# Expert rows added by the indirect DMA into two DRAM sums per token, instead of stored apart and summed by VectorE

### What is the reference?

```python
x = x + xattn(layernorm(x), ctx_1024, Wq1, ..., Wout, bout)      # 8 heads of 64, two directions
h = layernorm(x)
probs = softmax(h @ gate_w.T)
topk_w, topk_idx = top_k(probs, 4)
topk_w = topk_w / sum(topk_w)
scores = one_hot(topk_idx) weighted by topk_w                    # 8192 tokens x 16 experts
expert_out[e] = (silu(h @ w1[e]) * (h @ w3[e])) @ w2[e]
out = x + sum over e of expert_out[e] * scores[:, e]
```

### Which lines change?

The routing share now travels with each row (column D + 1 of `x_rows`), and ScalarE multiplies by it as it evicts, with two instructions in place of one copy. GpSimd scatters with an add in the DMA (`compute_op=ALU.add`) to one of two DRAM sums with a row per token; even groups add to the first, odd groups to the second. A group's scatter first waits until that of the group two before it has landed. The first sum starts as the residual `x_mid`, the second as zeros, which SyncE stores for each batch in the attention stage. All padding rows point into a dump area behind the sums. The last stage loads two 256 KB tiles per batch, adds them with one VectorE instruction, and stores the result. The loads of residual tiles during the expert stage are gone.

```diff
-    y_rows = nc.dram_tensor("y_rows", [DUMP + 2 * E * GROUP, D], F32, kind="Internal").ap()
-    mid_rows = nc.dram_tensor("mid_rows", [TOKENS, D], F32, kind="Internal").ap()
+    sums_z = [nc.dram_tensor(f"sums_z{i}", [DUMP + GROUP, D], F32, kind="Internal").ap() for i in range(2)]
...
-                    sp.dma_start(mid_dram[b - 1], x_mid[:, :, :]).then_inc(mid_stored, 16)
+                    sp.dma_start(z_dram[0][b - 1], x_mid[:, :, :]).then_inc(mid_stored, 16)
+                    sp.dma_start(z_dram[1][b - 1], spread(zero[:, :], 1, [P, ST, D])).then_inc(zero_stored, 16)
...
-                sp.dma_start(xg[r][:, :, 0:D + 1],
-                             x_rows[bass.ds(row, GROUP), 0:D + 1].rearrange("(n p) d -> p n d", p=P)).then_inc(xg_in[r], 16)
+                sp.dma_start(xg[r][:, :, 0:D + 2],
+                             x_rows[bass.ds(row, GROUP), 0:D + 2].rearrange("(n p) d -> p n d", p=P)).then_inc(xg_in[r], 16)
...
             for b in range(B):
-                if b >= 4:
-                    sp.wait_ge(z_step, ST * TOP_K * (b - 3))
-                sp.dma_start(y_in[b % 4][:, :, :, :], y_dram[b]).then_inc(y_back[b % 4], 16)
-                if b >= Z_AHEAD:
-                    load_z(b, y_back[b % 4])
+                if b >= 8:
+                    sp.wait_ge(z_step, b - 7)
+                for i in range(2):
+                    sp.dma_start(z[b][i][:, :, :], z_dram[i][b]).then_inc(z_back[b % 8], 16)
...
             def return_group(j, r):
 
                 if exists(j):
+                    o = (r - 2) % 4
+                    wait(pool, y_sent[o], 8 * (j + 2 - o))
                     wait_alone(pool, y_set, j + 1)
                     for i in range(2):
                         pool.indirect_dma_start(
-                            y_rows, bass.IndirectOffsetOnAxis(ap=xg[r][:, i, D:D + 1].bitcast(I32), axis=0),
-                            y_out[r % 4][:, i, :], None).then_inc(y_sent[r % 4], 16)
+                            sums_z[r % 2], bass.IndirectOffsetOnAxis(ap=xg[r][:, i, D:D + 1].bitcast(I32), axis=0),
+                            y_out[r % 4][:, i, :], None, compute_op=ALU.add).then_inc(y_sent[r % 4], 16)
...
-                    act.copy(flat(y_out[o][:, :, :]), flat(p_y[:, i, :, :])).then_inc(y_set, 1)
+                    x = xg[(r - 3) % LOADS]
+                    act.activation(y_out[o][:, 0, :], p_y[:, i, 0, :], ACT.Copy, scale=x[:, 0, D + 1:D + 2])
+                    act.activation(y_out[o][:, 1, :], p_y[:, i, 1, :], ACT.Copy, scale=x[:, 1, D + 1:D + 2]).then_inc(y_set, 1)
...
+                dve.tensor_copy(routed[:, :, :, D + 1], share[:, :, :]).then_inc(router_step, 1)
...
             for b in range(B):
-                dve.wait_ge(y_back[b % 4], 16 * (b // 4 + 1 + max(0, (b - Z_AHEAD) // 4 + 1)))
-                if b == 0:
-                    dve.wait_ge(z_back, 16 * Z_AHEAD)
-                for k in range(TOP_K):
-                    for t in range(ST):
-                        if k:
-
-                            dve.wait_ge(z_step, ST * TOP_K * b + ST * k + t - 1)
-                        dve.scalar_tensor_tensor(z[b][:, t, :], y_in[b % 4][:, t, k, :],
-                                                 share[:, ST * b + t, k:k + 1], z[b][:, t, :],
-                                                 ALU.mult, ALU.add).then_inc(z_step, 1)
+                dve.wait_ge(z_back[b % 8], 32 * (b // 8 + 1))
+                dve.tensor_tensor(z[b][0][:, :, :], z[b][0][:, :, :], z[b][1][:, :, :],
+                                  ALU.add).then_inc(z_step, 1)
```

More of the change, by code:

```diff
@@ L61, in xattn_moe_kernel @@
     TOKENS = B * S
-    TT = TOKENS // P
     GROUP = 2 * P
@@ L69, in xattn_moe_kernel @@
     MOST = TOKENS // GROUP
-    DUMP = TOKENS * TOP_K
+    DUMP = TOKENS
     PIECE = KT * INNER
     LOADS = 8
-    Z_AHEAD = 24
     TC = -(-GROUPS // P)
@@ L77, in xattn_moe_kernel @@
     assert GROUPS % LOADS == 0 and GROUPS >= 3 * LOADS
-    ROUTER_STEPS = 20
+    ROUTER_STEPS = 21
     x_rows = nc.dram_tensor("x_rows", [E * REGION + E * GROUP, ROW], F32, kind="Internal").ap()
-    y_rows = nc.dram_tensor("y_rows", [DUMP + 2 * E * GROUP, D], F32, kind="Internal").ap()
-    mid_rows = nc.dram_tensor("mid_rows", [TOKENS, D], F32, kind="Internal").ap()
+    sums_z = [nc.dram_tensor(f"sums_z{i}", [DUMP + GROUP, D], F32, kind="Internal").ap() for i in range(2)]
     group_table = nc.dram_tensor("group_table", [2, TC * P], I32, kind="Internal").ap()
@@ L104, in xattn_moe_kernel @@
         ones = sb("ones", [P, P], BF16)
-        share = sb("share", [P, TT, TOP_K])
         al = sb("al", [P, 2])
@@ L139, in xattn_moe_kernel @@
             middle_slot = sb("middle_slot", [P, PIECE], stack=a)[:, :]
-            pad_target = sb("pad_target", [P, 2 * E, 2], I32, a)
+            pad_target = sb("pad_target", [P, 2 * E, 2, 2], I32, a)
             small = lambda name, shape, dt=F32: sb(name, shape, dt, a)
@@ L161, in xattn_moe_kernel @@
             slot_i = small("slot_i", [P, ST, TOP_K], I32)
+            share = small("share", [P, ST, TOP_K])
+            zero = small("zero", [P, D])
         with ExitStack() as later:
@@ L164, in xattn_moe_kernel @@
                 late_slots = [sb(f"late_slot{i}", [P, PIECE], stack=loading)[:, :] for i in range(E // 2 + E // 4)]
-            z_ahead = [sb(f"z_ahead{i}", [P, ST, D], stack=later) for i in range(Z_AHEAD)]
+            sb("after_late", [P, (E // 2 + E // 4) * PIECE], stack=later)
             wgu_lo = sb("wgu_lo", [P, E, KT, 2, I], F32R, later)
@@ L192, in xattn_moe_kernel @@
         with ExitStack() as last:
-            sb("z_held", [P, Z_AHEAD * ST * D], stack=last)
-            y_in = [sb(f"y_in{i}", [P, ST, TOP_K, D], stack=last) for i in range(4)]
-            z = z_ahead + [sb(f"z{b}", [P, ST, D], stack=last) for b in range(Z_AHEAD, B)]
+            z = [[sb(f"z{i}_{b}", [P, ST, D], stack=last) for i in range(2)] for b in range(B)]
         with ExitStack() as a:
@@ L224, in xattn_moe_kernel @@
         y_sent = [sem(f"y_sent{i}") for i in range(4)]
-        y_back = [sem(f"y_back{i}") for i in range(4)]
-        z_back = sem("z_back")
+        z_back = [sem(f"z_back{i}") for i in range(8)]
+        zero_stored = sem("zero_stored")
         out_stored = sem("out_stored")
@@ L256, in xattn_moe_kernel @@
         out_dram = out.rearrange("b (t p) d -> b p t d", p=P)
-        mid_dram = mid_rows.rearrange("(b t p) d -> b p t d", t=ST, p=P)
-        y_dram = y_rows[0:DUMP, :].rearrange("(b t p k) d -> b p t k d", t=ST, p=P, k=TOP_K)
+        z_dram = [v[0:DUMP, :].rearrange("(b t p) d -> b p t d", t=ST, p=P) for v in sums_z]
+        dump_dram = [v[DUMP:DUMP + GROUP, :].rearrange("(t p) d -> p t d", p=P) for v in sums_z]
         early_slots = [flat(t) for t in (probs[0][:, :, :, :], probs[1][:, :, :, :], probsT[0][:, :, :, :], attnT[:, :, :])]
@@ L373, in pad @@
             eng.dma_start(to[:, :, 0:D], spread(bias[:, :], 1, [P, 2 * groups, D])).then_inc(pads_sent, 16)
-            eng.dma_start(to[:, :, D:D + 1].bitcast(I32), flat(pad_target[:, n:n + groups, :]).unsqueeze(2),
+            eng.dma_start(to[:, :, D:D + 2].bitcast(I32), pad_target[:, n:n + groups, :, :].rearrange("p g t c -> p (g t) c"),
                           allow_slow_non_contiguous=True).then_inc(pads_sent, 16)
@@ L422, in _ @@
             pad(sp, E * REGION, E, E)
+            sp.wait_ge(consts_set, 16)
+            for i in range(2):
+                sp.dma_start(dump_dram[i], spread(zero[:, :], 1, [P, ST, D])).then_inc(zero_stored, 16)
             with sp.Fori(1, B - 1) as b:
@@ L454, in next_group @@
                 load_group(LOADS * q + r, r)
[L456 to L466, removed]
+            with sp.Fori(1, GROUPS // LOADS) as q:
                 for r in range(LOADS):
@@ L491, in _ @@
                                base=0, pattern=[[1, P]], channel_multiplier=-1).then_inc(consts_set, 1)
-            pool.iota(pad_target[:, :, :], [[GROUP, 2 * E], [P, 2]], base=DUMP, channel_multiplier=1).then_inc(consts_set, 1)
+            pool.iota(pad_target[:, :, :, :], [[0, 2 * E], [P, 2], [0, 2]], base=DUMP, channel_multiplier=1).then_inc(consts_set, 1)
             pool.memset(mhalf[:, :], -0.5).then_inc(consts_set, 1)
@@ L497, in _ @@
                     (base[:, :], [[REGION, E]], 0, 0),
-                    (target[:, :, :], [[P * TOP_K, ST], [1, TOP_K]], 0, TOP_K),
+                    (target[:, :, :], [[P, ST], [0, TOP_K]], 0, 1),
                     (fills[:, :], [[GROUP, MOST]], 0, 0),
@@ L503, in _ @@
                           allow_small_or_imprecise_dtypes=True).then_inc(consts_set, 1)
+            pool.memset(zero[:, :], 0.0).then_inc(consts_set, 1)
             pool.wait_ge(const_in, 16 * N_CONST)
@@ L561, in _ @@
             stage_a(pool, iteration)
+            pool.wait_ge(mid_stored, 16 * B)
+            pool.wait_ge(zero_stored, 16 * (B + 2))
             def return_group(j, r):
                 if exists(j):
+                    o = (r - 2) % 4
```

(10 more changed lines are left out.)

### What does the profiler show before the change?

One profiled execution on the slowest core, in us unless ns is written; L12 is line 12 of the kernel. 1 busy time (PEld: TensorE's weight loads), 2 busy tenths in 40 slices (PEclk: granted clock), 3 DMA queues, 4 the chain that ended last, 5 costly groups with the idle time before them and its releaser, 6 DMA issues.

```text
span 2093.6 us, 52570 instructions
## 1 busy us (share of the span) xinstructions
PE 1862.8 (89%) x15778; PEld 1648.2 (79%) x15779; DVE 1400.3 (67%) x3205; ACT 1248.7 (60%) x3605; POOL 1220.8 (58%) x1683
## 2 busy tenths in 40 slices
PE   5889999999999999999999999999449999999600
PEld 4778888888888888888888888888349999999600
DVE  4456777666777676776667777667536666666598
ACT  4656666666766666766676676666225565556300
POOL 2356666666666666666666666666516666666500
PEclk9899999999999999999999999999769999999855
DMA  3431111111111111111111111110678666666599
GB/s 123 146 61 54 35 40 35 48 40 48 40 36 38 46 43 46 40 35 40 43 50 39 40 35 43 40 53 26 160 166 265 200 178 181 183 184 181 189 411 360
DMA packets 158599, 210.56 MB, mean 101 GB/s; under 512 B 24273, under 2 KB 131425, under 8 KB 158562
## 3 DMA queue, kind: packets, MB, share of 16 engines
q1 hardware_dynamic: 119394, 127.75, 20.7%
q0 software_dynamic: 26112, 71.86, 9.4%
q10 hardware_dynamic: 13056, 10.50, 1.8%
HBM read 113.02 MB, written 97.03 MB: 100 GB/s over the span
## 4 chain that ended last, share of the span: by engine, by line
PE 83%; DVE 6%; DMA 4%; SPq 2%; issue 2%; POOL 2%; ACT 1%; POOLq 0%; ACTq 0%; DVEq 0%
PE p_pt L1157 11%; PE p_av L1177 11%; PE p_gu L1352 10%; PE p_s L1140 10%; PE p_s L1081 8%; PE p_x L1210 5%; PE p_x L1081 4%; PE p_y L1370 4%; PE p_s L1091 4%; DVE z_ahead L1051 4%; PE p_xt L1341 3%; PE p_av L1081 2%; PE p_pt L1081 2%; PE p_av L1091 2%; PE p_pt L1091 2%
## 5 line engine op out<-in xcount | busy, mean ns | idle before, releaser
L521 POOL TENSOR_TENSOR probs<-probs,inv 128x256 f32<-128x256 f32 x1024 | 598.3, 615 | 366.4 <-DVE inv L870 365.6
L626 ACT ACTIVATE probs<-p_s,nmx 128x256 f32<-128x256 f32 x1024 | 473.8, 484 | 58.7 <-PE p_pt L1157 41.7
L863 DVE TENSOR_REDUCE nmx<-p_s 128x4 f32<-128x1024 f32 x256 | 312.2, 1220 | 144.6 <-PE p_s L1140 144.6
L568 POOL DMA_INDIRECT y_rows<-y_out,xg x288 | 276.9, 962 | 180.5 <-issue 95.7
L513 POOL DMA_INDIRECT x_rows<-routed,slot_i x256 | 256.7, 1003 | 150.8 <-DVE target L855 90.8
L1157 PE MATMUL p_pt<-ident,probs 128*128 128x128 f32 x2048 | 292.6, 279 | 5.8 <-POOL probs L521 3.9
L1157 PEld LDWEIGHTS p_pt<-ident,probs 128*128 128x128 f32 x2048 | 230.0, 142 | 38.9 <-issue 9.0
L1177 PE MATMUL p_av<-probsT,val 128*64 128x256 f32 x2048 | 254.2, 390 | 2.9 <-ACT val L598 2.7
L614 ACT COPY probsT<-p_pt 128x512 f32<-128x512 f32 x256 | 151.2, 591 | 167.4 <-PE p_pt L1157 167.4
L626 ACT ACTIVATION_READ_ACCUMULATOR probs<-p_s,nmx 128x1 f32 x1024 | 219.5, 214 | 0.0
L767 DVE COPY probsT<-p_pt 128x512 f32<-128x512 f32 x256 | 175.9, 687 | 36.9 <-PE p_pt L1157 34.0
(11 more groups left out here) (192 smaller groups left out, 4939.4 us busy)
## 6 DMA issues: line engine op xcount, KB each, us to landing
xg<-x_rows SPq DMA_DIRECT2D x144, 257.0 KB, 3.1
y_in<-y_rows SPq DMA_DIRECT2D x32, 1024.0 KB, 8.3
rows<-in_ctx_dram SPq DMA_DIRECT2D x32, 256.0 KB, 2.7
x_in<-in_x_dram SPq DMA_DIRECT2D x32, 256.0 KB, 2.8
mid_rows<-x_mid SPq DMA_DIRECT2D x32, 256.0 KB
z_ahead<-mid_rows SPq DMA_DIRECT2D x24, 256.0 KB
out_dram<-z_ahead ACTq DMA_DIRECT2D x24, 256.0 KB, 8.5
y_rows<-y_out,xg POOLq DMA_INDIRECT x288
```

The source lines that it names most:

```text
L521: pool.tensor_tensor(pr[:, h, t, :], pr[:, h, t, :], rc[:, g:g + 1].to_broadcast([P, S]), ALU.mult).then_inc(normed_p, 1)
L568: pool.indirect_dma_start(y_rows, bass.IndirectOffsetOnAxis(ap=xg[r][:, i, D:D + 1].bitcast(I32), axis=0), y_out[r % 4][:, i, :], None).th ...
L626: act.activation(probs[u % 2][:, h, t, :], p_s[:, 2 * (u % 2) + h, t * S:(t + 1) * S], ACT.Exp, bias=nmx[u % 2][:, g:g + 1], accum_out=sum ...
L863: dve.tensor_reduce(nmx[i][:, :], p_s[:, 2 * i:2 * i + 2, :].rearrange("p h (t k) -> p (h t) k", t=ST), AX.X, ALU.max, negate=True).then_i ...
```

### What were the times without the change?

| what | before |
|---|---|
| time, median of 3 runs | 2092.74 us |
| the profiled execution's own time | 2095.34 us |
| its span | 2093.6 us |
| PE, DVE, ACT, POOL busy over the span | 89%, 67%, 60%, 58% |
| window 1800 to 1900 us (expert stage): PE, DVE, ACT, POOL busy | 98.25, 64.71, 59.91, 66.61 us |
| the same window: DMA share, rate | 0.62, 183 GB/s |
| window 2000 to 2094 us (last stage): DVE busy, other engines | 85.37 us, 0 |
| the same window: DMA share, rate | 0.97, 382 GB/s |
| HBM read, written over the span | 113.02 MB, 97.03 MB |

### What was predicted before the run?

The prediction took full DMA engines to bound the last stage and expected the expert stage's new landing wait to be about hidden: 2092.7 - 39 + 6 = 2060 us, range 2040 to 2155 us.

### Faster or slower?

The edit cost 4.0% of the run time.

The changed kernel takes 2177.33 us, the median of 8 runs (2174.26 to 2181.14), against 2094.58 us before (8 runs, 2090.02 to 2097.62): a ratio of 1.0398, 95% interval 1.0387 to 1.041. It is slower by about 83 us. The profiled execution after spans 2174.0 us, before 2093.6 us.

What follows compares the result with a forecast made beforehand.

Steps and rivals of the forecast that it cites:

- GpSimd's room in the expert stage: Expert stage: GpSimd's own floor is (277 + 95.7)/144 = 2.59 us a group, with 2.90 us taken now.
- another 84.8 us: Expert stage: GpSimd idles 84.8 us for ScalarE, beside 95.7 us lost to issue gaps.
- from 2.59 us up: Expert stage: longer issues by GpSimd would slow the kernel as a late landing does; no size given.
- The wait for the group two before: Expert stage: add lands in about 4.1 us, so the wait is about hidden; 6 us may be lost, break-even near 4.7 us.
- The prediction's strongest case for a slower kernel: Expert stage: add lands in 5.5 us, two groups take 7.1 us, stage grows 94 us, end 2148 us; slower overall 0.37.
- The last stage: Kernel's end, DMA-bound: 25.2 MB at 350 to 400 GB/s, about 76 us instead of 115, 39 us gained.
- The attention stage: Extra stores of zeros cost about nothing, as DMA is at a tenth or two and TensorE full.

### Why was the prediction wrong?

The forecast was 2060 us, a gain of 33 us, with a range from 2040 to 2155 us; the kernel took 2177 us.

**The main cause: an indirect DMA that adds takes GpSimd 1547 ns to issue, and one that stores takes 962 ns.** There are 288 of them in the expert stage. With the gap of 0.30 us a group of two costs GpSimd 3.70 us, where the stage had taken 2.90 us a group (TensorE was busy 98.25 of 100 us), so GpSimd became the engine that paces the stage, and it grew from 417.3 to 538.6 us. With the add taken out and all else kept, the issue was 959 ns, the stage 421.7 us and the time 2062.3 us: near the forecast, which had priced a kernel without a longer issue. With the add taken out and a memset of 0.71 us put ahead of each scatter, so that GpSimd needed 1.85 us a scatter as with the add, the stage was 532.7 us and the time 2169.9 us (ratio 1.0337 to the kernel before, against 1.0398 of the change). So GpSimd's time alone gives some nine tenths of the loss against the kernel without the add. With the add kept on rows half as long the issue stayed at 1547 ns and the time at 2174.3 us, so halving the bytes did not shorten it.

The Trainium skill, in the page "DMA: Bandwidth & Descriptors", section "SWDGE vs HWDGE vs iDMA", says that a core of GpSimd runs a program that computes the bytes of the descriptors. The traces agree as far as they reach: the time stands on GpSimd's own row, does not change with the length of the rows, and comes with 144 packets a scatter where the store has 48. That the extra packets cause the extra time is not shown: no run changed their number alone.

Point by point:

- **GpSimd's room in the expert stage.** The prediction put GpSimd's own floor at 2.59 us a group against the 2.90 us that the stage took. For a store that was about right. Its "another 84.8 us" of idling for ScalarE was a misreading: 39.1 us of them lie before the first issue. Within the stage GpSimd waited 45.7 us for ScalarE, and 276.9 + 95.7 + 45.7 us make the 418.3 us from the first issue's start to the last one's end. **The step that failed is that the floor of a store was carried over to the add**: the sum had no term for a longer issue. It was named in half a sentence, as something that would cost "from 2.59 us up", without a size. Measured, the floor is 3.70 us a group. As a term of the prediction's own sum that is 144 x 0.80 = 115 us, and 2092.7 - 39 + 115 = 2169 us, against 2177 us measured.
- **The wait for the group two before.** The prediction put the danger here, estimated a landing of about 4.1 us, and booked 6 us. The landings in the chain of waits of the changed kernel are 3.6 to 4.9 us, so the landing was about right. Without the wait (four sums in turn) the stage was 6.6 us shorter. That this is near the 6 us is in part luck: they were booked for a stage of 2.90 us a group, and the group between now occupies GpSimd for 3.70 us, which makes the wait easier to meet.
- **The prediction's strongest case for a slower kernel** was an add that lands in 5.5 us, with which two groups take 7.1 us and the whole 2148 us. It had the right direction and the wrong mechanism, and the long issues cost more than that: two groups took 7.5 us.
- **The last stage.** Forecast 76 us instead of 115, 39 us gained; measured 70.5 us, 44.7 us gained, at 379 GB/s where 350 to 400 were assumed. At that rate the 25.2 MB take 66.5 us, so the first load and the drain came to 4 us together, where 8 to 9 us were booked.
- **The attention stage.** The prediction gave the stores of zeros "about nothing". The first scatter of the expert stage came 2.4 us later with 32 tiles of zeros, and another 15 us later with 96 tiles (one profiled execution each).
- **The DMA engines.** The prediction did not count them in the expert stage. An add takes 1.08 us of the 16 engines, a store 0.34 us. With the loads the DMA share in the stage rose from 0.62 to 0.85. It was not the bound here: the kernel with a memset and plain stores, at a DMA share near 0.46, was as slow within 4 us of span. It would be close behind: 0.86 of the 3.74 us of a group (538.6/144) is 3.2 us of DMA work, above the 2.9 us of the stage before. That is an estimate; no run had a quick issue and an add together.

What stays open: the ratio of the kernel with the 0.71 us memset is 0.6% (13 us) short of the change's, the profiled span only 4 us. The two kernels' stages differ by 5.9 us (538.6 and 532.7 us), and with the add kept but the wait taken out the stage was 532.0 us, so the wait is the likely difference; the later landing adds 1.4 us. The rest of the 13 us was not traced to a cause. Why the issue of an add takes 1547 ns was not shown either.

### What carries over to other kernels?

When a DMA gets a new mode, first price what its issue costs the engine that issues it, and then its landing: here the same line took 60% longer to issue, at unchanged size, and an engine that had a tenth to spare then paces the stage. An engine that is busy but for gaps of the smallest size seen (0.30 us here) sets the pace, whatever the chain of waits names; a landing that falls inside such a gap held nothing up. Moving a sum from VectorE in a short last stage into DMAs of a long stage pays only if the long stage has room on the engine that issues them and on the DMA engines.

### What did the runs show of the hardware?

- The issue of an indirect DMA of 128 rows from SBUF to DRAM takes GpSimd 962 ns as a store of 1 KB rows, 1547 ns as an add of 1 KB rows, and 1547 ns as an add of 512 B rows.
- The queue shows 48 packets for such a store, 32 of 4 KB and 16 of 4 B, and 144 for the add, 128 of one row each and 16 of 4 B. The DMA engines' time, all 16 together, is 0.34 us for the store, 1.08 us for the add, and 0.71 us for the add with half the bytes: halving the bytes took away only a third.
- The last add lands 3.79 us after its issue began, the last store 2.43 us. Of the 1.36 us between them 0.59 us is the longer issue; from the end of the issue it is 2.24 us against 1.47 us. In the Trainium skill, page "DMA: Bandwidth & Descriptors", section "Rules for kernel authors", an accumulating DMA is said to read its destination and to write it later with nothing holding the bytes between, so that another write in between is lost; that is what the wait for the group two before guards against. The rest of the longer landing would fit with the read, and that is not shown; no run here took the guard away with the same sums.
